# Eight-core Fourier and attention tower: two units' inverse transforms interleaved over four row groups of TensorE, their splits made 1024 columns wide, and GpSimd's jobs reordered

## The chip, the cores and the metric

The kernel runs on all 8 cores of one Trainium2 chip. Each core does the same program on its own 8 of the 64 images, and the cores exchange nothing. The metric is the device time in microseconds (us) of the slowest core.

## The reference

The reference runs a Fourier-operator network with four layers on 64 images of 64x64, and then two token blocks (attention and a mixture of experts). What the change touches is the Fourier part:

```
for i in range(L):                      # L = 4
    x1 = fourier_layer(h, fw[i])        # rfft2, 12+12 x 12 modes mixed, irfft2
    x1 = jax.nn.relu(conv1x1(x1, w1_w[i], w1_b[i]))
    x1 = conv1x1(x1, w2_w[i], w2_b[i])
    h = h + x1
h = conv1x1(h, q1_w, q1_b)
h = jax.nn.relu(h)
h = conv1x1(h, q2_w, q2_b)
```

The kernel keeps h as a spectrum of the few modes used. In each layer it mixes the modes, goes back to the image for the relu, and transforms forward again.

## The kernel before

There is no scheduler: each engine has a program written out by hand, executed in order, and engines wait for one another on counting semaphores. Per layer `l` there are two parts.

*Spectral part.* Sum of spectra (`d_product`, `lift`), transposes, mode mixing (`mix`), back to channels (`to_channels`, `w1_mix`), and the split of the result into a high and a low float16 half (`y_split`). Between these, TensorE gets the head's products of the layer before (`q_product(l - 1, ...)`, through `fill`), or multiplications by zero in layer 0 (`keep_warm`).

*Transform part.* The 32 channels are eight *units* of four channels, two units to a *pair*. For each pair `t_product` makes the inverse transform along x into the two-bank tile `bank_t`. ScalarE copies it to float16 (`t_h`, line 848) and VectorE subtracts to get the rest (`t_l`, line 958). For each unit `u_product` makes the inverse transform along y from these halves: six steps of two matmuls, each with 32 rows of contraction and 512 columns. A unit has two of the four 32-row groups of the array (even units groups 0 and 1, odd units groups 2 and 3), and two banks: U for even units, Q (in the last layer G) for odd ones. ScalarE takes the relu of each bank into `r_h` (line 891), and VectorE gets the rest `r_l` (line 1023), each in two instructions of 512 columns. A unit may overwrite its banks when `r_l` of the unit two before is done (semaphore `r_low`).

In layers 0 to 2, `g_product` transforms each unit forward along y (24 short matmuls into one of two G banks). ScalarE copies G (line 901); GpSimd splits the copy for units 0 to 5 (`g_split`, lines 351 and 353). In layer 3 `q_product` (12 matmuls of 64 rows) takes its place.

GpSimd also makes, once for each layer, the table of the head's weights (`q_split(l)`, lines 341 to 346: three operations on 128x2048), and adds the head's sums of a layer to an accumulator (`head_share(l)`, line 359). ScalarE copies these sums out of the Q banks at the start of the transform part of layers 1 and 2 (line 883, semaphore `q_out`).

TensorE's order in the transform part is: unit 0, x transform of pair 1, unit 1, g of unit 0, unit 2, x transform of pair 2, g of unit 1, unit 3, g of unit 2, and so on.

## Time and profile before

| what | value |
|---|---|
| median of 3 runs | 284.94 us (284.8 to 285.25) |
| the profiled execution | 287.88 us |
| its span on the slowest core (core 6) | 285.9 us |
| busy share of TensorE matmul, VectorE, ScalarE, GpSimd | 95%, 58%, 44%, 39% |
| stretches | layer 0 transform 40.7 to 61.4; layers 1, 2, 3 transform from 95.2, 149.8, 204.9; tokens from 230.3 |

Times below are microseconds from the start of the span of core 6, in the profiled execution. A line number (L599) is that of the listing above. PE is TensorE's matmuls, PEld its weight loads, DVE VectorE, ACT ScalarE, POOL GpSimd. The time of the execution is about 2 us longer than the span, which goes from the first to the last instruction.

### The profile page before, as it was taken

The page shows a single profiled execution, that of the slowest core. Times are in us where ns is not written, and L with a number is a line of the kernel's source. Part 1 is how long each engine was busy: PE and PEld are TensorE (multiplying, and loading weights), DVE is VectorE, ACT ScalarE, POOL GpSimd, SP SyncE. Part 2 cuts the span into 40 slices and gives each one's busy share as a digit, 9 for nine tenths or more (in the row PEclk, how much of TensorE's full clock was granted, in tenths as well). Part 3 has the DMA queues.
Part 4 walks back from the last instruction along what each step waited for, and adds up shares of the span by engine and source line. Part 5 has one row for each costly group of instructions (what it writes and reads, how often), then busy time and mean ns, then how long its engine had stood idle before and what let it go on. Part 6 is the DMA issues. An engine that isn't in the chain of part 4 may idle for free.

```text
span 285.9 us, 7252 instructions; the slowest of 8 cores (278.2 to 285.9 us)
## 1 busy us (share of the span) xinstructions
PE 271.3 (95%) x3115; PEld 183.3 (64%) x3115; DVE 166.3 (58%) x371; ACT 127.2 (44%) x241; POOL 111.4 (39%) x95
## 2 busy tenths in 40 slices
PE   8999899999999999999999989999999988999892
PEld 4779855668876565779846648797544345466452
DVE  5072658755446567372556673537375476787784
ACT  2042657742346568241648661445254441370240
POOL 5000069699400699300009999930000012173113
PEclk9999999999999999999999999999999989799999
DMA  6999700000180000000710000000000000000000
GB/s 142 318 289 357 224 1 2 3 2 2 37 284 14 2 2 2 2 0 2 236 59 1 3 2 3 2 2 0 2 0 2 0 0 2 0 3 0 0 2 18
DMA packets 3365, 14.50 MB, mean 51 GB/s; under 512 B 905, under 2 KB 1094, under 8 KB 3206
## 3 DMA queue, kind: packets, MB, share of 16 engines
q1 hardware_dynamic: 3248, 13.94, 15.5%
q8 instruction: 25, 0.41, 0.6%
q10 hardware_dynamic: 86, 0.09, 0.1%
q14 instruction: 6, 0.05, 0.1%
HBM read 13.91 MB, written 0.13 MB: 49 GB/s over the span
## 4 chain that ended last, share of the span: by engine, by line
PE 76%; DVE 13%; POOL 4%; ACT 3%; issue 2%; DMA 1%; DVEq 0%; ACTq 0%; POOLq 0%
PE bank_q L637 14%; DVE y_split L1005 6%; PE bank_u L599 6%; PE bank_q L459 5%; PE bank_g L541 5%; PE bank_q L599 4%; PE bank_u L541 4%; PE bank_t L576 4%; PE bank_g L615 3%; PE bank_g L512 3%; PE bank_t L541 3%; PE bank_t L650 2%; PE bank_g L599 2%; DVE r_l L1023 2%; PE bank_u L512 2%
## 5 line engine op out<-in xcount | busy, mean ns | idle before, releaser
L341 POOL TENSOR_TENSOR q_full<-pack_rest,q_w_spread 128x2048 f32<-128x2048 f32 x4 | 14.8, 3710 | 87.3 <-PE bank_q L637 53.9
L1023 DVE SCALAR_TENSOR_TENSOR r_l<-bank_u,r_h 128x512 f16<-128x512 f32 x32 | 20.6, 686 | 22.7 <-ACT r_h L891 22.6
L409 POOL TENSOR_TENSOR s_block_diagonal<-s_block_diagonal,minus_half 128x2 f32<-128x2 f32 x8 | 5.6, 696 | 58.3 <-DVE s_block_diagonal L1071 58.3
L459 PE MATMUL bank_q<-zeros 128*128 128x512 f16 x75 | 25.3, 472 | 0.9 <-DVE zeros L950 0.9
L637 PE MATMUL bank_q<-r_h,q_h 64*128 64x512 f16 x128 | 25.8, 380 | 0.0
L637 PE MATMUL bank_q<-r_l,q_h 64*128 64x512 f16 x128 | 25.5, 376 | 0.0
L637 PE MATMUL bank_q<-r_h,q_l 64*128 64x512 f16 x128 | 25.5, 376 | 0.0
L891 ACT ACTIVATE r_h<-bank_u 128x512 f16<-128x512 f32 x32 | 17.4, 595 | 15.7 <-PE bank_u L599 15.7
L958 DVE TENSOR_TENSOR t_l<-bank_t,t_h 128x1024 f16<-128x1024 f32 x16 | 19.6, 1225 | 7.4 <-ACT t_h L848 5.7
L615 PEld LDWEIGHTS bank_g<-pack_half,r_h 128*128 128x128 f16 x384 | 16.1, 96 | 6.8 <-issue 3.8
L576 PEld LDWEIGHTS bank_t<-pack_half,y_split 112*128 112x128 f16 x256 | 14.4, 98 | 8.8 <-issue 6.4
L615 PE MATMUL bank_g<-pack_half,r_l 128*128 128x48 f16 x192 | 17.7, 183 | 1.8 <-DVE r_l L1023 1.3
L576 PE MATMUL bank_t<-pack_half,y_split 112*128 112x128 f16 x256 | 17.9, 220 | 1.4 <-DVE y_split L1005 1.4
L615 PE MATMUL bank_g<-pack_half,r_h 128*128 128x48 f16 x384 | 18.9, 183 | 0.2
L848 ACT ACTIVATE t_h<-bank_t 128x1024 f16<-128x1024 f32 x16 | 16.4, 1026 | 5.6 <-PE bank_t L576 5.6
L353 POOL TENSOR_TENSOR gs_l<-mode_products,gs_h 128x384 f16<-128x384 f32 x18 | 18.0, 1000 | 1.4
L1023 DVE SCALAR_TENSOR_TENSOR r_l<-bank_q,r_h 128x512 f16<-128x512 f32 x24 | 15.4, 683 | 4.2 <-ACT r_h L891 4.2
L615 PEld LDWEIGHTS bank_g<-pack_half,r_l 128*128 128x128 f16 x192 | 15.0, 96 | 2.6 <-DVE r_l L1023 2.5
L599 PE MATMUL bank_u<-t_h,pack_half 32*128 32x512 f16 x128 | 16.6, 377 | 0.0
L346 POOL TENSOR_TENSOR q_l<-q_full,q_h 128x2048 f16<-128x2048 f32 x4 | 16.3, 4080 | 0.3
L863 ACT ACTIVATE s_block_diagonal<-bank_t 32x384 f32<-32x384 f32 x16 | 7.7, 481 | 18.8 <-PE bank_t L523 18.6
L541 PE MATMUL bank_g<-mode_weights,s_block_diagonal 128*64 128x64 f32 x256 | 15.9, 279 | 0.0
(268 smaller groups left out, 621.8 us busy)
## 6 DMA issues: line engine op xcount, KB each, us to landing
mode_weights<-in_w_modes SPq DMA_DIRECT2D x12, 768.0 KB, 7.9
mode_weights<-in_split SPq DMA_DIRECT2D x1, 2024.0 KB, 11.2
pack_rest<-in_rest SPq DMA_DIRECT2D x1, 831.5 KB, 13.9
head_acc<-in_x_head SPq DMA_DIRECT2D x4, 128.0 KB, 12.3
pack_half<-in_half SPq DMA_DIRECT2D x1, 312.0 KB, 13.8
pack_token<-in_token SPq DMA_DIRECT2D x1, 298.0 KB, 17.4
pack_fwd<-in_fwd SPq DMA_DIRECT2D x1, 160.0 KB, 2.9
pack_first<-in_first SPq DMA_DIRECT2D x1, 134.0 KB, 3.1
```

The source lines that it names most:

```text
L353: P.tensor_tensor(y_spectrum(t, 1, n), t.g_full[n % 2], y_spectrum(t, 0, n), ALU.subtract).then_inc(gp_low, 1)
L459: mm(bank[:], t.zeros[:].broadcast_to((128, 128)), t.zeros[:].broadcast_to((128, COLS)), start=True, stop=True)
L541: last = mm(o[:, :, j], t.s_bd[:, g, j, :, 2 * x3 + p], t.modes[l % 2][:, g, j, 2 * x3 + p], start=True, stop=True)
L576: last = mm(T[:, 128 * b:128 * b + 128], t.ys[0:112, b, 8 * p:8 * p + 8].rearrange("p a n -> p (a n)"), c["inv_x_h" if i == 0 else "inv_x_ ...
L599: last = mm(u_banks(l, n)[i][:], c["inv_y_" + b][own, 128 * k:128 * k + 128], t.t1[a][own, n // 2 % 2, k], start=(step == 0), stop=(step = ...
L615: last = mm(o, t.r[a][:, n, i, 128 * q:128 * q + 128], c["fwd_y_" + b], start=(a == 0 and b == "h"), stop=(a == 1))
L637: last = mm(QB[h][:], t.q[b][half, l % 2, 2 * n + i].rearrange("p m y -> p (m y)"), t.r[a][half, n, i], start=(first and i == 0 and step = ...
L848: A(t.t1[0][:, n % 2].rearrange("p k (b x) -> p k b x", x=S), T[:].rearrange("p (b k x) -> p k b x", k=2, x=S), cp).then_inc(t_high, 1)
L891: A(t.r[0][:, n, h], u_banks(l, n)[h][:], ACT.Relu).then_inc(r_high, 1)
L958: V.tensor_tensor(t.t1[1][:, n % 2].rearrange("p k (b x) -> p k b x", x=S), T[:].rearrange("p (b k x) -> p k b x", k=2, x=S), t.t1[0][:, n ...
L1005: V.tensor_tensor(t.ys[LO:LO + ROW, b, :, 0:KY], W1_BANKS[b // 2][64 * (b % 2):64 * (b % 2) + ROW, 0:C * KY].rearrange("p (a n) -> p a n", ...
L1023: V.scalar_tensor_tensor(t.r[1][:, n, h], u_banks(l, n)[h][:], 0.0, t.r[0][:, n, h], ALU.max, ALU.subtract).then_inc(r_low, 1)
```

## The change

1. The six banks U0, U1, G0, G1, Q0, Q1 become three tiles of two banks each; the two banks of a unit lie side by side in one tile.
2. `u_product` is cut into `u_ready`, `u_step`, `u_pair_first` and `u_pair_second`. Of a pair's two units, the even one does its first three steps alone; then its last three steps alternate with the first three of the odd one, so that consecutive matmuls stand in all four row groups; the odd unit's last three steps follow after the x transform of the next pair and one g product.
3. Relu and rest of a unit are each one instruction of 1024 columns, counted once per unit.
4. `g_product` waits for the whole unit, not for each half.
5. GpSimd does, in layers 1 and 2, `head_share`, `g_split`, `q_split` of the next layer, in this order. Before, it was `q_split`, `g_split`, `head_share`.

```
-                q_split(2)
-                g_split(1)
-                head_share(1)
-                q_split(3)
-                g_split(2)
-                head_share(2)
+                for l in range(1, L - 1):
+                    head_share(l)
+                    g_split(l)
+                    q_split(l + 1)
...
+                    if n >= 2:
+
+                        pe.wait_ge(r_low, l * OG + n - 1)
...
+                def u_step(l, n, step):
+
+                    a, b, k = ((0, "h"), (0, "l"), (1, "h"))[step // 2] + (step % 2,)
+                    for i in range(2):
+                        own = slice(32 * (2 * (n % 2) + i), 32 * (2 * (n % 2) + i) + 32)
+                        last = mm(u_banks(l, n)[:, COLS * i:COLS * i + COLS], c["inv_y_" + b][own, 128 * k:128 * k + 128], t.t1[a][own, n // 2 % 2, k], start=(step == 0), stop=(step == 5))
+                    if step == 5:
+                        last.then_inc(u_ps, 1)
+
+                def u_pair_first(l, p):
+
+                    u_ready(l, 2 * p)
+                    for step in range(3):
+                        u_step(l, 2 * p, step)
+                    u_ready(l, 2 * p + 1)
+                    for step in range(3):
+                        if step == 1:
+                            pe.wait_ge(t_low, l * OG // 2 + p + 1)
+                        u_step(l, 2 * p, 3 + step)
+                        u_step(l, 2 * p + 1, step)
+
+                def u_pair_second(l, p):
+
+                    for step in range(3, 6):
+                        u_step(l, 2 * p + 1, step)
...
                     for n in range(OG):
-                        u_product(l, n)
+                        if n % 2 == 0:
+                            u_pair_first(l, n // 2)
+                        else:
+                            u_pair_second(l, n // 2)
                         if n % 2 == 0 and n // 2 + 1 < OG // 2:
                             t_product(l, n // 2 + 1)
...
-                            for h in range(2):
-                                act.wait_ge(u_ps, 2 * (l * OG + n) + h + 1)
-                                if l > 0 and h == 0:
-
-                                    act.wait_ge(q_ps, (l - 1) * OG + n + 1)
-                                A(t.r[0][:, n, h], u_banks(l, n)[h][:], ACT.Relu).then_inc(r_high, 1)
+                            act.wait_ge(u_ps, l * OG + n + 1)
+                            if l > 0:
+
+                                act.wait_ge(q_ps, (l - 1) * OG + n + 1)
+                            A(t.r[0][:, n].rearrange("p i n -> p (i n)"), u_banks(l, n)[:], ACT.Relu).then_inc(r_high, 1)
...
-                            for h in range(2):
-                                dve.wait_ge(r_high, 2 * (l * OG + n) + h + 1)
-                                V.scalar_tensor_tensor(t.r[1][:, n, h], u_banks(l, n)[h][:], 0.0, t.r[0][:, n, h], ALU.max, ALU.subtract).then_inc(r_low, 1)
+                            dve.wait_ge(r_high, l * OG + n + 1)
+                            V.scalar_tensor_tensor(t.r[1][:, n].rearrange("p i n -> p (i n)"), u_banks(l, n)[:], 0.0, t.r[0][:, n].rearrange("p i n -> p (i n)"),
+                                                   ALU.max, ALU.subtract).then_inc(r_low, 1)
```

TensorE, layer 0, before: the second pair's even unit, which comes behind the g product of unit 0 and ahead of the x transform of pair 2. `r_low` and `t_high` are the semaphores waited for.

```order
L599 MATMUL bank_u<-t_h,pack_half 128x512 [waits r_low,t_high]
L599 MATMUL bank_u<-t_h,pack_half 128x512 [waits r_low]
L599 MATMUL bank_u<-t_h,pack_half 128x512 x6
L599 MATMUL bank_u<-t_l,pack_half 128x512 [waits t_low]
L599 MATMUL bank_u<-t_l,pack_half 128x512 x3
L576 MATMUL bank_t<-pack_half,y_split 128x128 [waits t_low]
```

TensorE, the same place after the change:

```order
L597 MATMUL bank_u<-t1_h,pack_half 128x512 [waits r_low,t_high]
L597 MATMUL bank_u<-t1_h,pack_half 128x512 x5
L597 MATMUL bank_u<-t1_h,pack_half 128x512 [waits r_low,t_high]
L597 MATMUL bank_u<-t1_h,pack_half 128x512
L597 MATMUL bank_q<-t1_h,pack_half 128x512 x2
L597 MATMUL bank_u<-t1_l,pack_half 128x512 [waits t_low]
L597 MATMUL bank_u<-t1_l,pack_half 128x512
L597 MATMUL bank_q<-t1_h,pack_half 128x512 x2
L597 MATMUL bank_u<-t1_l,pack_half 128x512 x2
L597 MATMUL bank_q<-t1_h,pack_half 128x512 x2
L574 MATMUL bank_t<-pack_half,y_split 128x128 [waits t_low]
```

The wait of the odd unit for its bank (the second `r_low`, which is for unit 1, the last unit before) has moved from behind the x transform and a g product to behind the even unit's first six matmuls, and the even unit's other six matmuls stand behind it.

VectorE, layer 0, before, from the rest of unit 0 on:

```order
L1023 SCALAR_TENSOR_TENSOR r_l<-bank_u,r_h 128x512 [waits r_high] x2
L958 TENSOR_TENSOR t_l<-bank_t,t_h 128x1024 [waits t_high]
L1023 SCALAR_TENSOR_TENSOR r_l<-bank_q,r_h 128x512 [waits r_high] x2
L1023 SCALAR_TENSOR_TENSOR r_l<-bank_u,r_h 128x512 [waits r_high] x2
L958 TENSOR_TENSOR t_l<-bank_t,t_h 128x1024 [waits t_high]
```

VectorE after:

```order
L1039 SCALAR_TENSOR_TENSOR r_l<-bank_u,r_h 128x1024 [waits r_high]
L975 TENSOR_TENSOR t_l<-bank_t,t_h 128x1024 [waits t_high]
L1039 SCALAR_TENSOR_TENSOR r_l<-bank_q,r_h 128x1024 [waits r_high]
L1039 SCALAR_TENSOR_TENSOR r_l<-bank_u,r_h 128x1024 [waits r_high]
L975 TENSOR_TENSOR t_l<-bank_t,t_h 128x1024 [waits t_high]
```

The order is the same; two instructions have become one of twice the width, which waits for the whole relu.

## Rows read from the trace of the kernel before

**Rows 1.** Stretches of core 6: length, busy time by engine (count), clock, DMA.
```profile
core 6: us, PE busy (x) PEld busy (x) DVE busy (x) ACT busy (x) POOL busy (x), PEclk, DMA share, GB/s
40.70:61.36 20.66, 20.04 (x338) 12.17 (x340) 15.08 (x22) 14.19 (x26) 17.28 (x16) 1.00 0.01 3
95.22:115.96 20.74, 20.12 (x338) 12.21 (x340) 14.26 (x20) 15.14 (x28) 19.89 (x17) 1.00 0.01 2
149.97:170.84 20.87, 20.12 (x338) 12.10 (x336) 14.25 (x20) 15.07 (x28) 20.10 (x17) 1.00 0.01 3
204.95:230.30 25.35, 25.34 (x241) 10.69 (x240) 13.89 (x19) 11.51 (x19) 0.00 (x0) 1.00 0.00 1
```

**Rows 2.** Chain that ended last, layer 0 transform: start, us, engine, what.
```profile
45.21 1.40 PE bank_u L599 x12
46.61 1.00 PE bank_t L576 x16
47.60 0.60 PE bank_g L615 x24
48.21 1.40 PE bank_q L599 x12
49.61 0.71 PE bank_g L615 x24
50.32 1.40 PE bank_u L599 x12
```

**Rows 3.** Its end, between layer 0 and layer 1.
```profile
57.53 1.44 PE bank_q L599 x12
58.97 0.59 ACT r_h L891
59.57 0.02 issue
59.59 1.30 DVE r_l L1023 x2
60.89 0.05 issue
60.94 0.42 PE bank_g L615 x10
61.36 1.40 PE bank_q L637 x12
```

**Rows 4.** Timeline of PE, PEld: starts of the y transform and of zero products.
```profile
40.63 1.04 PE L599 MATMUL bank_u<-t_h,pack_half 32*128 32x512 f16 x8
42.03 1.07 PE L576 MATMUL bank_t<-pack_half,y_split 112*128 112x128 f16 x16
45.14 0.82 PE L599 MATMUL bank_u<-t_h,pack_half 32*128 32x512 f16 x6
45.13 0.54 PEld L599 LDWEIGHTS bank_u<-t_h,pack_half 32*128 32x128 f16 x8
95.15 1.04 PE L599 MATMUL bank_u<-t_h,pack_half 32*128 32x512 f16 x8
149.75 1.04 PE L599 MATMUL bank_u<-t_h,pack_half 32*128 32x512 f16 x8
```

**Rows 5.** ACT and DVE beside it, timeline of layers 0 and 1.
```profile
42.13 1.08 ACT L891 ACTIVATE r_h<-bank_u 128x512 f16<-128x512 f32 x2 [2.15 <-PE bank_u L599]
43.13 1.02 ACT L848 ACTIVATE t_h<-bank_t 128x1024 f16<-128x1024 f32 x1
41.15 0.28 DVE L1010 COPY grid_part<-bank_q 128x128 f32<-128x128 f32 x1
95.26 1.08 ACT L883 ACTIVATE d_spectrum<-bank_q 128x512 f32<-128x512 f32 x2 [2.32 <-PE bank_q L637]
106.81 0.49 ACT L901 ACTIVATE mode_products<-bank_g 128x384 f32<-128x384 f32 x1 [1.57 <-POOL gs_l L353]
```

**Rows 6.** Groups of instructions: count, busy, mean ns, idle before.
```profile
L1023 DVE SCALAR_TENSOR_TENSOR r_l<-bank_u,r_h 128x512 f16<-128x512 f32 x32 | 20.6, 686 | 22.7 <-ACT r_h L891 22.6
L891 ACT ACTIVATE r_h<-bank_u 128x512 f16<-128x512 f32 x32 | 17.4, 595 | 15.7 <-PE bank_u L599 15.7
L958 DVE TENSOR_TENSOR t_l<-bank_t,t_h 128x1024 f16<-128x1024 f32 x16 | 19.6, 1225 | 7.4 <-ACT t_h L848 5.7
L848 ACT ACTIVATE t_h<-bank_t 128x1024 f16<-128x1024 f32 x16 | 16.4, 1026 | 5.6 <-PE bank_t L576 5.6
L599 PE MATMUL bank_u<-t_h,pack_half 32*128 32x512 f16 x128 | 16.6, 377 | 0.0
```

**Rows 7.** Timeline of POOL, layer 2 into layer 3.
```profile
149.97 3.71 POOL L341 TENSOR_TENSOR q_full<-pack_rest,q_w_spread 128x2048 f32<-128x2048 f32 x1 [33.03 <-PE bank_q L637]
159.73 0.51 POOL L351 CAST gs_h<-mode_products 128x384 f16<-128x384 f32 x1
186.10 2.13 POOL L403 TENSOR_TENSOR b2hl<-mode_weights,b2hl 1x1024 f16<-1x1024 f32 x1
```

**Rows 8.** Stretches of the token part, columns as in Rows 1.
```profile
230.30:234.00 3.70, 2.66 (x19) 2.21 (x20) 2.79 (x11) 2.89 (x6) 0.13 (x1) 0.91 0.00 0
234.00:238.00 4.00, 3.73 (x14) 1.61 (x13) 2.39 (x11) 0.65 (x2) 1.27 (x2) 0.66 0.02 4
270.00:274.00 4.00, 2.73 (x21) 1.23 (x20) 2.87 (x16) 1.07 (x3) 1.52 (x3) 1.00 0.00 0
274.00:278.00 4.00, 4.00 (x25) 2.52 (x23) 3.59 (x22) 2.23 (x5) 0.00 (x0) 1.00 0.01 4
```

More of the change, by code:

```diff
@@ L237, in build_program @@
         T = ctx.enter_context(nc.psum_tensor("bank_t", [128, 2 * COLS], f32))
-        U0, U1, G0, G1, Q0, Q1 = (ctx.enter_context(nc.psum_tensor("bank_" + n, [128, COLS], f32)) for n in ("u0", "u1", "g0", "g1", "q0", "q1"))
-        T0, T1 = T[:, 0:COLS], T[:, COLS:2 * COLS]
-        LEFT, RIGHT = (T0, T1, U0[:]), (U1[:], G0[:], G1[:])
-        W1_BANKS = (T0, U1[:], T1, G0[:])
+        U, G, Q = (ctx.enter_context(nc.psum_tensor("bank_" + n, [128, 2 * COLS], f32)) for n in "ugq")
+        (T0, T1), (U0, U1), (G0, G1), (Q0, Q1) = ((x[:, 0:COLS], x[:, COLS:2 * COLS]) for x in (T, U, G, Q))
+        LEFT, RIGHT = (T0, T1, U0), (U1, G0, G1)
+        W1_BANKS = (T0, U1, T1, G0)
         MIX = (RIGHT, LEFT, RIGHT)
@@ L244, in build_program @@
         FULL = ((0, 1, 4, 6, 7), (0, 1, 2, 3))
-        HID_BANKS, Y_BANKS = (T0, T1, U0[:]), (U1, G0, G1, Q1)
+        HID_BANKS, Y_BANKS = (T0, T1, U0), (U1, G0, G1, Q1)
         UNITS = L * OG
@@ L287, in u_banks @@
             if n % 2 == 0:
-                return UB
-            return QB if l < L - 1 else GB
+                return U
+            return Q if l < L - 1 else G
         def experts_of(n):
@@ L458, in keep_warm @@
                     for _ in range(count):
-                        mm(bank[:], t.zeros[:].broadcast_to((128, 128)), t.zeros[:].broadcast_to((128, COLS)), start=True, stop=True)
+                        mm(bank, t.zeros[:].broadcast_to((128, 128)), t.zeros[:].broadcast_to((128, COLS)), start=True, stop=True)
                 pe.wait_ge(warm, 1)
@@ L577, in t_product, with u_ready @@
                     last.then_inc(t_ps, 1)
-                def u_product(l, n):
+                def u_ready(l, n):
                     pe.wait_ge(t_high, l * OG // 2 + n // 2 + 1)
@@ L590, in u_product @@
                         pe.wait_ge(wvo_sb, 2)
-                    for step, (a, b, k) in enumerate((a, b, k) for a, b in ((0, "h"), (0, "l"), (1, "h")) for k in range(2)):
-                        if step == 4:
-                            pe.wait_ge(t_low, l * OG // 2 + n // 2 + 1)
-                        for i in range(2):
-                            if step == 0 and n >= 2:
-                                pe.wait_ge(r_low, 2 * (l * OG + n - 2) + i + 1)
-                            own = slice(32 * (2 * (n % 2) + i), 32 * (2 * (n % 2) + i) + 32)
-                            last = mm(u_banks(l, n)[i][:], c["inv_y_" + b][own, 128 * k:128 * k + 128], t.t1[a][own, n // 2 % 2, k], start=(step == 0), stop=(step == 5))
-                            if step == 5:
-                                last.then_inc(u_ps, 1)
+                    if n >= 2:
[20 more added lines that the diff above has]
+                        u_step(l, 2 * p + 1, step)
                 def g_product(l, n):
@@ L612, in g_product @@
                             for a, b in ((0, "h"), (0, "l"), (1, "h")):
-                                if a == 1 and q == 0:
-                                    pe.wait_ge(r_low, 2 * (l * OG + n) + i + 1)
+                                if a == 1 and q == 0 and i == 0:
+                                    pe.wait_ge(r_low, l * OG + n + 1)
                                 last = mm(o, t.r[a][:, n, i, 128 * q:128 * q + 128], c["fwd_y_" + b], start=(a == 0 and b == "h"), stop=(a == 1))
@@ L625, in q_product @@
                         pe.wait_ge(head_w, 2)
-                    pe.wait_ge(r_low, 2 * (l * OG + (n if l == L - 1 else OG - 1) + (0 if last_unit else 1)))
+                    pe.wait_ge(r_low, l * OG + (n if l == L - 1 else OG - 1) + (0 if last_unit else 1))
                     if last_unit:
-                        pe.wait_ge(r_high, 2 * UNITS)
+                        pe.wait_ge(r_high, UNITS)
                     for i in pairs:
@@ L633, in q_product @@
                             if last_unit and a == 1:
-                                pe.wait_ge(r_low, 2 * (l * OG + n) + i + 1)
+                                pe.wait_ge(r_low, UNITS)
                             for h in range(2):
                                 half = slice(64 * h, 64 * h + 64)
-                                last = mm(QB[h][:], t.q[b][half, l % 2, 2 * n + i].rearrange("p m y -> p (m y)"), t.r[a][half, n, i],
+                                last = mm(QB[h], t.q[b][half, l % 2, 2 * n + i].rearrange("p m y -> p (m y)"), t.r[a][half, n, i],
                                           start=(first and i == 0 and step == 0), stop=(final and i == 1 and step == 2))
```

6 lines of the change are left out of this document (3 added, 3 removed).

## The prediction

> **What bounds the kernel now.** The change touches only the transform parts, so I read the stretches by engine first. The four transform parts take 20.66, 20.74, 20.87 and 25.35 us, and TensorE is busy in all but 0.6 us of each, while ScalarE and VectorE are busy 11 to 15 us [rows 1]. Then the chain of waits: in layer 0 it is TensorE without a break, and one pair of units costs 1.40 + 1.00 + 0.60 + 1.40 + 0.71 = 5.11 us (y transform, x transform, g, y transform, g) [rows 2]. Only at the end does the chain leave TensorE: relu 0.59, two rests 1.30, and 0.42 of the last g [rows 3]. So TensorE's own work sets these parts, and there is slack behind it: the bank of an odd unit is wanted again 0.71 + 1.40 + 1.00 + 0.60 = 3.71 us after that unit ended (g, even unit, x transform, g), and it is free after the relu and the rests, about 2 us.
>
> **What the edits take away.** A unit's six steps take 1.40 us, 0.233 a step [rows 2]. A step is two matmuls in two row groups, and these do run together: six matmuls span 0.82, so with 0.377 for one [rows 4, 6], three pairs start (0.82 - 0.377) / 2 = 0.22 apart. If four run together as two do, the six steps in the middle of a pair take the time of three, a gain of 0.70 per pair, 16 pairs, 11.2 us of TensorE's work.
>
> No row shows four groups at once. Lower bound of such a quad: 0.223, the spacing of pairs. Upper bound: 0.467, two steps one after the other. Eight weight loads span 0.54, so with 0.09 for one they start 0.064 apart [rows 4], and four of them want 0.26. I take 0.25, near the pair and the loads. Each 0.01 us of it is worth 3 x 4 x 4 x 0.01 = 0.48 us in all.
>
> The Trainium skill ("TensorE: Matmul & The Clock Gate", Measured speedup vs the span model) gives 3.07 times for four row tiles of 32 rows and 512 columns. On the 0.22 of a slot an estimate from that page is 4 / 3.07 x 0.22 = 0.29 for a quad, and the total below would be 1.9 us more.
>
> **What they add: a wait on the path.** The bank of the odd unit is now wanted by the matmuls in the middle. Between the end X of odd unit 2p-1 and that point TensorE has only one g (0.65, the mean of 0.60 and 0.71) and three steps (0.70): 1.35 us. The chain that frees the bank is longer. Relu of 1024 columns: the nearest row is the copy of the same size out of PSUM, 1.026; two relus in a row, 1.08, bound it above [rows 5, 6]. Rest of 1024 columns: the subtraction of that size takes 1.225; below, 1.19 is twice the 0.595 of a bare 512-column pass, above, the two rests at 1.30 [rows 3, 6]. I take 1.03 and 1.22. Handovers: y transform at 40.63, next work at 42.03, relu at 42.13, so 0.10 after TensorE is through; 0.04 to VectorE; 0.05 back [rows 3 to 5]. Sum: 0.10 + 1.03 + 0.04 + 1.22 + 0.05 = 2.44 after X. TensorE is 1.09 us early, and behind its wait stand the even unit's last steps, and with them everything.
>
> **One pair in layers 0 to 2.** Y is the end of an even unit. x transform 1.00, g 0.65, three steps 0.70: X = Y + 2.35. ScalarE in that time does relu (0.10 to 1.13), the copy `t_h` (1.10 to 2.12) and the copy of g (to 2.47), each of which starts up to 0.13 before the last one's record ends, so it is free for the next relu at X + 0.10 = 2.45. VectorE: rest 1.17 to 2.39, `t_l` to 3.53, so free at 3.52 when the relu is done. Bank free at 2.35 + 2.44 = 4.79, three quads 0.75: next Y after 5.54 us, against 5.11 now.
>
> The first interval has no g ahead of X, but there the rest waits for `t_l` (3.45 to 4.67, TensorE at 4.72): 5.47. Start: 0.70 + 0.75, and before the quads a wait that was covered: in layer 0 the grid copy (VectorE, 41.15 + 0.28, wanted at 40.63 + 0.70, so 0.10), in layers 1 and 2 the sums' copies out of Q (95.26 + 1.08 = 96.34 and 0.05 back, wanted at 95.15 + 0.70, so 0.54) [rows 4, 5]. End, after the last Y: X at 1.35, relu 1.45 to 2.48, rest 2.52 to 3.74, TensorE at 3.79, and then nearly all of the last g, 0.65, since a whole unit is waited for: 4.44. Before, 0.42 was left there [rows 3].
>
> - Layer 0: 1.55 + 5.47 + 2 x 5.54 + 4.44 = 22.54, against 20.66: +1.88.
> - Layer 1: 0.44 more for the other wait, 22.98, against 20.74: +2.24.
> - Layer 2: 22.98, against 21.02: +1.96. Its part starts on TensorE at 149.75 and ends 0.07 before the 170.84 of the stretch; the 0.28 over layer 1 is what follows.
>
> **GpSimd's order.** In layer 2 the head's table starts at 149.97 and the first split of g only at 159.73 [rows 7], and in layer 1 ScalarE waits 1.57 us for a split [rows 5]. TensorE hardly feels it, thanks to the two G banks: layer 1 costs 0.08 more than layer 0, layer 2 0.28 more. That is the whole gain, already in the sums. The table of layer 3 now falls at the start of layer 3's spectral part and delays what follows on GpSimd by three operations, 9.8 us (149.97 to 159.73); the token weights end near 198 instead of 188.23 [rows 7], and TensorE wants them after 231. Covered by over 30 us. The head's sums, now first, are two additions of 1.25 us in a time when GpSimd has no split to do.
>
> **Layer 3.** `q_product`, 1.40, stands where g stood. Now a pair is 3 x 1.40 + 1.00 + 1.40 = 6.60. After: X = Y + 1.00 + 1.40 + 0.70 = 3.10, bank free at 5.54, quads 0.75: 6.29. Sum: 1.45 + 5.47 + 2 x 6.29 + tail (X 2.10, rest done 4.54, eight matmuls left, 0.93) 5.47 = 24.97, against 25.35: -0.38. Here the wait is mostly filled, and the edit pays.
>
> **Sum.** 1.88 + 2.24 + 1.96 - 0.38 = +5.7 us. Made against the profiled execution that is 287.88 + 5.7 = 293.6. Its time stands 2.9 above the median; the parts are work that every execution has, so the same 5.7 goes on 284.94: **290.6 us**.
>
> **Rivals.**
>
> *The bank is free in time, and TensorE's saving comes through (faster).* One place: the wait ahead of the quads. It is hidden if relu and rest of a unit take 1.16 us together instead of 2.25 (1.35 less 0.19 of handovers); from about 1.82 down (5.54 - 5.11 = 0.43 less) layers 0 to 2 would break even. Then a pair costs 5.11 - 0.65, and 16 pairs bring 10.4 us less: 274.5. For it speaks only that the operations become fewer; against it that 1024 columns cost 1.026 and 1.225 in rows of 16 instructions each [rows 6]. 7 in 100.
>
> *The quads do not overlap.* Four groups go at 0.467 per quad: 0.217 x 48 = 10.4 more, 301. For it: nobody has four at once in this trace. Against it: the groups are as separate as the two that do overlap. 6 in 100.
>
> *The clock falls.* TensorE would idle some 1.1 us in 5.5, 20%. After 230.3 it works 2.66 of 3.70 us and the granted clock of the next 4 us is 0.66; after 270 it works 2.73 of 4.00 and the next clock stays 1.00 [rows 8]. So such gaps are sometimes followed by a fall. A clock of 0.66 over 4 us is 2.7 us at the lower level (1.2 GHz), and 1.36 us of work lost; once in each transform part, 4 x 1.36 = 5.4 more, 296. 12 in 100.
>
> *It does not change the path:* no gain from quads and none lost in waits would need both to cancel, as a quad of 0.13 would do; 2 in 100.
>
> **How the numbers follow.** The forecast, +5.7, has 70 in 100; what is left, 3, goes to its upper side. Its own range: quads 0.223 take off 1.3, no start waits another 1.2, so 288; quads of 0.29 and a rest at 1.30 (0.08 x 4 in each part, 1.3) add 3.2, so 294. The 80% range reaches into the clock's case: 288 to 296. A measurement of this kernel can tell about 0.2% from no change, 0.6 us. Slower by more than that: forecast, clock, no overlap and the rest, 0.91. Within it: 0.02. Faster: 0.07.
>
> **What would show it.** The chain in layers 0 to 2 should alternate between TensorE, ScalarE's relu and VectorE's rest in each pair, not only at the end; TensorE should show an idle time of 1.1 us ahead of the seventh matmul of each even unit but the first, released by `r_l`. Transform parts: 22.5, 23.0, 23.0, 25.0 us. Relus of 1024 columns at 1.03 and rests at 1.22. Twelve matmuls of the middle in 0.75. ScalarE should no longer wait for GpSimd. The granted clock in these parts should stay 1.00. Wrong would be: parts near 18 us (the wait is not there), or a middle of 1.4 us.

## The result, and the profile after

The changed kernel takes 301.57 us (median of 4 runs, 299.5 to 301.77), the kernel before 285.1 in the runs beside it: ratio 1.0531, interval [1.0432, 1.063]. It is slower, by 16.5 us in the medians and not by 5.7, and its time lies above the range of the prediction. The profiled execution took 301.45 us, its span 299.7 on core 6, against 285.9 before. (Medians here and below are over all runs of a kernel and ratios over its undisturbed ones, and of two experiments, wide instructions alone and with the early wait, the profiled execution was a disturbed one, 1.4% above the median, so that only clean parts and the places of falls are read from it.)

First the stretches of core 6, columns as in [rows 1]: transform parts of layers 0 to 3, and the spectral parts between them.

```profile
40.36:63.83 23.47, 18.59 (x339) 11.26 (x338) 14.37 (x14) 13.89 (x18) 17.62 (x16) 0.97 0.01 3
63.83:98.76 34.93, 34.63 (x418) 26.19 (x418) 16.37 (x30) 13.40 (x26) 12.42 (x7) 0.97 0.23 69
98.76:123.75 24.99, 19.71 (x339) 11.46 (x338) 13.56 (x12) 14.98 (x20) 13.56 (x15) 0.93 0.01 2
123.75:159.29 35.54, 35.23 (x420) 26.67 (x418) 16.37 (x30) 13.40 (x26) 7.43 (x3) 0.95 0.16 60
159.29:184.32 25.03, 19.73 (x339) 11.87 (x338) 13.65 (x12) 15.04 (x20) 12.77 (x15) 0.93 0.01 2
218.60:243.95 25.35, 23.46 (x240) 9.44 (x234) 13.10 (x11) 11.08 (x11) 0.00 (x0) 1.00 0.00 1
```

Then the parts of layers 0, 2 and 3 where the granted clock (the third column from the end) stayed at 1.00, on core 2:

```profile
40.66:63.78 23.12, 18.25 (x337) 10.94 (x337) 14.36 (x14) 13.90 (x18) 17.26 (x16) 1.00 0.01 3
156.59:180.11 23.52, 18.25 (x338) 10.95 (x337) 13.56 (x12) 14.98 (x20) 12.79 (x15) 1.00 0.01 2
214.21:239.71 25.50, 23.64 (x241) 9.58 (x240) 13.10 (x11) 11.09 (x11) 0.00 (x0) 1.00 0.01 1
```

Against [rows 1] TensorE's busy time in the part of layer 0 has fallen from 20.04 to 18.25 us, by 1.8 of the 2.6 that the overlap promised (four pairs at 0.65), and the part has grown from 20.66 to 23.12: TensorE now idles 4.9 us of it. Parts at a clock of 1.00 I call *clean*. They are 23.13, 23.52, 23.52 and 25.50 (that of layer 1 is clean on core 4, for one), against 20.66, 20.74, 21.02 and 25.40: 2.47 + 2.78 + 2.50 + 0.10 = 7.85 us more.

The other half is the clock. On core 6 layer 0's part is 0.34 over clean, the spectral part behind it 1.07 (33.86 is clean), layer 1's part 1.47, the spectral part behind it 1.69 (33.85 is clean), layer 2's part 1.51: 6.08 together. 7.85 + 6.08 is 13.9, against the 13.8 by which the spans differ (start and token stretches make up the rest). It is not the same on each core. Core 2 lost 1.6 in these five stretches. Cores 0 and 5 lost 4.6 in layer 0 alone. The whole part of core 5, and pieces of it:

```profile
36.56:64.33 27.77, 23.84 (x338) 13.91 (x338) 14.55 (x14) 14.23 (x18) 17.84 (x16) 0.75 0.01 2
40.00:44.00 4.00, 2.66 (x44) 1.29 (x42) 2.91 (x3) 1.80 (x3) 3.92 (x2) 0.81 0.00 0
44.00:48.00 4.00, 4.00 (x52) 3.00 (x46) 1.79 (x2) 2.48 (x3) 1.72 (x4) 0.50 0.00 0
52.00:56.00 4.00, 4.00 (x52) 3.00 (x46) 1.68 (x2) 2.48 (x3) 0.00 (x0) 0.50 0.01 4
```

The clock is at its lower level (0.50, 1.2 GHz) from about 42.5 on for some 14 us: in the 27.77 us of the part the mean is 0.75. The fall came within the wait of 0.88 us ahead of the second pair's quads (42.2 to 43.1; a *quad* is four matmuls in the four row groups); ahead of the first g TensorE had waited 0.46. At half clock TensorE is busy all the time, which hides the waits: whoever reads busy shares alone sees nothing wrong.

The slowest core is not the one that lost most. Core 1 lost 7.9 us by falls and its span is 295.4, core 6 lost 6.1 and its span is 299.7, since layer 0 begins at 35.4 on core 1 and at 40.4 on core 6. The kernel before has such differences too: its spans of 278.2 to 285.9 go with starts of layer 0 from 33.7 to 40.6, and its layers take the same time on all cores within 0.1 us a stretch.

The chain that ended last, layer 0 on core 6 (start, us, what), answers to [rows 2] and [rows 3]:

```profile
42.17 1.03 ACT r_h L908
43.21 0.02 issue
43.23 1.23 DVE r_l L1039
44.45 1.13 DVE t_l L975
45.59 1.14 DVE r_l L1039
46.73 0.14 issue
46.86 0.39 PE bank_u L597 x2
...
51.14 1.24 DVE r_l L1039
52.38 0.14 issue
```

It is no longer TensorE without a break. From the end of a pair's even unit it goes through that unit's relu, then through VectorE without a gap (rest of the even unit, the subtraction `t_l`, rest of the odd unit), and comes back to TensorE only for the middle of the next pair. The timeline of TensorE at the second of these places:

```profile
50.72 0.82 PE L597 MATMUL bank_u<-t_h,pack_half 32*128 32x512 f16 x6
52.52 0.39 PE L597 MATMUL bank_u<-t_h,pack_half 32*128 32x512 f16 x2 [0.98 <-DVE r_l L1039]
52.52 0.39 PE L597 MATMUL bank_q<-t_h,pack_half 32*128 32x512 f16 x2
52.73 0.39 PE L597 MATMUL bank_u<-t_l,pack_half 32*128 32x512 f16 x2
52.75 0.38 PE L597 MATMUL bank_q<-t_h,pack_half 32*128 32x512 f16 x2
52.95 0.39 PE L597 MATMUL bank_u<-t_l,pack_half 32*128 32x512 f16 x2
52.97 0.38 PE L597 MATMUL bank_q<-t_h,pack_half 32*128 32x512 f16 x2
53.27 1.07 PE L574 MATMUL bank_t<-pack_half,y_split 112*128 112x128 f16 x16
```

Quads follow each other every 0.21 to 0.22 us, and each is four matmuls of 0.39 that run together. The wait ahead of them is 0.98. And the page's groups, relu and rest, against [rows 6]:

```profile
L1039 DVE SCALAR_TENSOR_TENSOR r_l<-bank_u,r_h 128x1024 f16<-128x1024 f32 x16 | 19.6, 1225 | 39.8 <-ACT r_h L908 39.8
L908 ACT ACTIVATE r_h<-bank_u 128x1024 f16<-128x1024 f32 x16 | 16.4, 1023 | 33.9 <-PE bank_u L597 33.9
```

Their durations are those forecast (1.22 and 1.03). The 1024-column form saves each engine a little work (rests 19.6 us against 20.6, relus 16.4 against 17.4) and gives it away in when the first half may be used. TensorE's waits in layer 1 (us in total, times, longest):

```profile
PE bank_u L597 <- DVE r_l L1039: 2.8, 3, 1.0
PE bank_g L630 <- DVE r_l L1039: 1.4, 2, 1.0
PE bank_u L597 <- ACT d_spectrum L901: 0.5, 1, 0.5
PE bank_g L630 <- ACT r_h L908: 0.5, 1, 0.5
```

Three waits ahead of the quads of the later pairs, 0.9 to 1.0 each, one of 0.5 ahead of the first quads and one of 0.4 to 0.5 ahead of the first g, and behind the last unit 0.5 and 1.0.

### The profile page after: what moved, and what is told of

Same layout as the page of the kernel before. It is cut to its first block, busy times and chain, and to the rows that moved or that the text cites. A ratio compares the mean times of both kernels' runs of the same rounds, so it can differ in the third digit from the quotient of the medians.

```text
span 299.7 us, 7188 instructions; the slowest of 8 cores (293.0 to 299.7 us)
## 1 busy us (share of the span) xinstructions
PE 269.8 (90%) x3115; PEld 181.2 (60%) x3115; DVE 163.3 (55%) x339; ACT 126.0 (42%) x209; POOL 111.4 (37%) x95
## 4 chain that ended last, share of the span: by engine, by line
PE 66%; DVE 23%; ACT 7%; issue 3%; POOL 1%; DVEq 0%; ACTq 0%
PE bank_q L652 13%; DVE r_l L1039 10%; PE bank_q L457 6%; DVE y_split L1022 6%; ACT r_h L908 6%; PE bank_u L597 5%; PE bank_g L539 5%; PE bank_u L539 4%; DVE t_l L975 3%; PE bank_g L510 3%; PE bank_t L539 2%; PE bank_t L665 2%; PE bank_g L630 2%; PE bank_t L574 2%; PE bank_u L510 2%
## 5 line engine op out<-in xcount | busy, mean ns | idle before, releaser
L1039 DVE SCALAR_TENSOR_TENSOR r_l<-bank_u,r_h 128x1024 f16<-128x1024 f32 x16 | 19.6, 1225 | 39.8 <-ACT r_h L908 39.8
L908 ACT ACTIVATE r_h<-bank_u 128x1024 f16<-128x1024 f32 x16 | 16.4, 1023 | 33.9 <-PE bank_u L597 33.9
L597 PE MATMUL bank_u<-t_h,pack_half 32*128 32x512 f16 x128 | 19.5, 382 | 10.4 <-DVE r_l L1039 9.2
L652 PE MATMUL bank_q<-r_h,q_h 64*128 64x512 f16 x128 | 26.6, 392 | 0.9 <-DVE r_l L1039 0.9
L652 PE MATMUL bank_q<-r_l,q_h 64*128 64x512 f16 x128 | 26.3, 388 | 0.3 <-DVE r_l L1039 0.3
L652 PE MATMUL bank_q<-r_h,q_l 64*128 64x512 f16 x128 | 26.5, 391 | 0.0
L359 POOL TENSOR_TENSOR head_acc<-head_acc,d_spectrum 128x512 f32<-128x512 f32 x4 | 5.0, 1264 | 51.7 <-ACT d_spectrum L901 51.7
L975 DVE TENSOR_TENSOR t_l<-bank_t,t_h 128x1024 f16<-128x1024 f32 x16 | 19.5, 1218 | 6.3 <-ACT t_h L866 6.3
L630 PE MATMUL bank_g<-pack_half,r_h 128*128 128x48 f16 x384 | 19.6, 186 | 0.5 <-ACT r_h L908 0.5
L574 PE MATMUL bank_t<-pack_half,y_split 112*128 112x128 f16 x256 | 18.8, 226 | 1.4 <-DVE y_split L1022 1.4
L866 ACT ACTIVATE t_h<-bank_t 128x1024 f16<-128x1024 f32 x16 | 16.4, 1023 | 6.4 <-PE bank_t L574 6.4
L597 PEld LDWEIGHTS bank_u<-t_h,pack_half 32*128 32x128 f16 x128 | 5.3, 92 | 22.7 <-issue 20.3
L351 POOL CAST gs_h<-mode_products 128x384 f16<-128x384 f32 x18 | 9.0, 502 | 26.4 <-ACT mode_products L918 26.4
```

Source lines behind the costliest of these rows:

```text
L574: last = mm(T[:, 128 * b:128 * b + 128], t.ys[0:112, b, 8 * p:8 * p + 8].rearrange("p a n -> p (a n)"), c["inv_x_h" if i == 0 else "inv_x_ ...
L597: last = mm(u_banks(l, n)[:, COLS * i:COLS * i + COLS], c["inv_y_" + b][own, 128 * k:128 * k + 128], t.t1[a][own, n // 2 % 2, k], start=(s ...
L630: last = mm(o, t.r[a][:, n, i, 128 * q:128 * q + 128], c["fwd_y_" + b], start=(a == 0 and b == "h"), stop=(a == 1))
L652: last = mm(QB[h], t.q[b][half, l % 2, 2 * n + i].rearrange("p m y -> p (m y)"), t.r[a][half, n, i], start=(first and i == 0 and step == 0 ...
L866: A(t.t1[0][:, n % 2].rearrange("p k (b x) -> p k b x", x=S), T[:].rearrange("p (b k x) -> p k b x", k=2, x=S), cp).then_inc(t_high, 1)
L908: A(t.r[0][:, n].rearrange("p i n -> p (i n)"), u_banks(l, n)[:], ACT.Relu).then_inc(r_high, 1)
```

## The experiments

In each, *clean* parts are read as above; a ratio is against the kernel before, with its 95% interval. The kernel before ran again beside each group of experiments, with medians from 285.1 to 287.3, so a difference between medians of two groups is uncertain by about 2 us.

### Zero products in every wait

`fill_gap` puts 128x512 products of zeros, which nothing reads, ahead of each wait, and the wait for `t_low` ahead of those that write the bank of the x transform; the rest is the changed kernel.

```
...
+                    if p or l:
+                        pe.wait_ge(t_low, l * OG // 2 + p + 1)
+                        fill_gap(1 if l == L - 1 else 4 if p else 2, T0)
                     u_ready(l, 2 * p + 1)
...
+                            if n == OG - 1:
+                                fill_gap(3, T0)
...
                     if l < L - 1:
+                        fill_gap(4, T0)
                         g_product(l, OG - 1)
```

> The changed kernel, with products of zeros (128x512, into the x transform's bank or a G bank that is free) put into TensorE's waits: 2 ahead of the first quads of layers 1 and 2, 4 ahead of those of each later pair (1 in layer 3), 3 ahead of the first g, 3 and 4 ahead of the last two. They take 0.22 us each and end about when the wait does. Theory A (the clock falls because TensorE idles): granted clock 1.00 in the transform parts and the spectral parts behind them on all cores, transform parts 23.1, 23.5, 23.5, 25.5 us, median near 293 (285.1 + 7.9, the clean sum). Theory B (matmuls in four row groups at once draw the clock down): falls as in the changed kernel, median near 301. What the fills cost themselves if a wait is shorter than they are: up to 0.3 us a part.

Measured: 294.73 us, 1.0272 [1.0217, 1.0327], with the clock at 1.00 in all parts of all eight cores.

```profile
36.52:59.70 23.18, 22.95 (x360) 12.70 (x360) 14.36 (x14) 13.89 (x18) 17.72 (x16) 1.00 0.01 3
```

With more work for TensorE the kernel is 7 us faster than the changed one. What is left, +7.8 us over the kernel before beside it (286.91), is the clean loss (7.85, and 8.6 in this kernel, where the fill makes layer 3's part 0.64 longer). So the slowdown has two parts of about one size: waits, and the clock that falls because of them. The quads all stand in this kernel, so they alone do not bring the clock down.

### The early wait alone

The kernel before, in which an even unit waits after three of its steps for the bank that the odd unit will want. No quads, no wide instructions.

```
+                        if step == 3 and n % 2 == 0 and n >= 2:
+                            pe.wait_ge(r_low, 2 * (l * OG + n))
```

> The kernel before with one wait added: even unit 2p (p > 0) waits after its first six matmuls for the rest of unit 2p-1, which it doesn't need. No quads, no wide splits, GpSimd as before. The wait falls 1.35 us after unit 2p-1 ended and opens about 2.15 after it, 0.8 us of idle TensorE in 9 pairs, nearly none in layer 3: clean time +7 us, 292. Theory A (idle time draws the clock): granted clock falls in the transform parts here too, median 294 to 300. Theory B (quads draw it): clock 1.00, median 292. That the placing of the wait costs nothing: 285.

Measured: 292.33 us, 1.0213 [1.0159, 1.0266]; parts 22.99 in layers 0 to 2 and 25.65, +6.8 us (5.4 in the medians). The waits here are shorter than in the changed kernel, and the clock stayed at 1.00 in the parts of every core. Of the two theories of the expectation that is the outcome of the second, by which the quads draw the clock down; wide instructions with the early wait, below, decide against it.

```profile
PE bank_u L601 <- DVE r_l L1025: 1.8, 3, 0.7
```

One moved wait costs the greater part of the clean loss by itself.

### The 1024-column relu and rest alone

The changed kernel with the units' order and GpSimd's order of before.

```
...
-                        if n % 2 == 0:
-                            u_pair_first(l, n // 2)
-                        else:
-                            u_pair_second(l, n // 2)
+                        u_product(l, n)
```

> The wide splits alone: units of six steps in the order of before, GpSimd in the order of before, relu and rest 1024 columns each. TensorE's work is that of before, the bank is wanted 3.7 us after a unit's end and free after 2.5, so no wait in the middle; but each g waits for a whole unit. Expected: +0.7 at the end of each of layers 0 to 2 and up to 0.3 in the middle of each, layer 3 +0.3: median 287 to 288.5, clock 1.00. If the wide splits are the costly part of the change (rival), 293 and more.

Measured: 292.91 us, 1.0214 [1.0157, 1.0271]. Clean parts 21.62, 21.80, 21.80 and 26.22, +3.6. The time is nearer to the rival's 293 than to the 287 to 288.5 expected. The expectation missed the clock: it falls behind the ends of the parts, where TensorE waits 0.5 us for the whole relu and 1.0 for the whole rest. Behind layer 1 this happened on all eight cores, and in the other runs too the mean clock of most cores is 0.964 to 0.975, where the kernel before mostly has 0.974 to 0.993. The spectral part there (core 0) takes 35.11 for 33.86:

```profile
115.67:150.78 35.11, 34.80 (x419) 26.12 (x418) 16.37 (x30) 13.44 (x26) 0.00 (x0) 0.96 0.19 60
```

So the width costs something even where nobody waits for the banks: at the end of each part, twice, once in the wait and once in the clock behind it.

### GpSimd's order alone

The kernel before with the loop `head_share(l)`, `g_split(l)`, `q_split(l + 1)`, as the diff of the change has it.

> GpSimd's order of after alone. Layer 2's transform part goes from 21.02 to 20.7, layer 1's stays 20.74; median 284.8, within the noise of no change. ScalarE's waits of 1.6 and 1.8 us for GpSimd's split in layers 1 and 2 should be gone. If the reordering hurts (the rival: the token weights come late, or GpSimd's table beside the spectral part slows VectorE), 286 and more.

Measured in 10 runs: 285.52 us, 0.9962 [0.993, 0.9994]; parts 20.66 in layers 0 to 2 and 25.40, so -0.44. The order is worth what it did in layers 1 and 2, and nothing comes due later (the spectral part ahead of layer 3 takes 34.10, as before).

### The change with halves

The changed kernel, with relu and rest in two instructions of 512 columns and counted twice.

```
...
-                            A(t.r[0][:, n].rearrange("p i n -> p (i n)"), u_banks(l, n)[:], ACT.Relu).then_inc(r_high, 1)
+                            for h in range(2):
+                                A(t.r[0][:, n, h], u_banks(l, n)[:, COLS * h:COLS * h + COLS], ACT.Relu).then_inc(r_high, 1)
...
```

> The changed kernel with relu and rest in halves of 512 columns again, each counted and waited for as before; quads and GpSimd's order stay. The chain that frees a bank shortens from 2.44 to about 2.1 us and the last g overlaps its own rests: transform parts near 21.7, 22.3, 22.3, 24.0 us, +2.4 us in all against the kernel before, 287.5 at clock 1.00. Theory 'the width of the splits is half of the clean loss': this. Rival 'the early wait alone makes the loss': parts stay above 22.8 and 25. Clock: TensorE still idles 0.9 us ahead of the quads, as long as with the early wait alone, where the clock stayed; the waits at the end of a layer are short again. If the waits at the end draw the clock, it stays 1.00; if those of the middle do, it falls.

Measured: 291.91 us, 1.0148 [1.0085, 1.0212]. Clean parts 22.07, 22.45, 22.45 and 24.03, +3.2. But the clock fell in the middles, on all cores, where TensorE still waits three times, 1.4 and twice 0.8 us, and no longer behind the ends, where the wait is 0.4. Core 6, layer 1 and what follows:

```profile
92.77:117.18 24.41, 20.98 (x338) 12.52 (x336) 14.20 (x20) 15.33 (x28) 12.13 (x15) 0.86 0.01 2
117.18:151.04 33.86, 33.55 (x419) 25.88 (x418) 16.43 (x31) 13.42 (x26) 8.96 (x3) 1.00 0.17 63
```

The width is 7.85 - 3.18 = 4.7 of the clean loss.

### The middle one by one

The changed kernel, where the even unit's last six matmuls all stand ahead of the odd unit's first six, so that no quad is written.

```
+                    pe.wait_ge(t_low, l * OG // 2 + p + 1)
+                    for step in range(3, 6):
+                        u_step(l, 2 * p, step)
                     for step in range(3):
-                        if step == 1:
-                            pe.wait_ge(t_low, l * OG // 2 + p + 1)
-                        u_step(l, 2 * p, 3 + step)
                         u_step(l, 2 * p + 1, step)
```

> The changed kernel with the same matmuls in another order: behind the wait the even unit's last three steps come first, then the odd unit's first three, instead of turn by turn. If TensorE starts matmuls strictly in program order, only two groups are at work at a time: middle 1.3 us instead of 0.65, the even unit's end as early as now, the parts up to 0.65 us a pair longer where TensorE is waited for, 2 to 8 us in all, 303 to 309. If a matmul of an idle row group starts while earlier ones of other groups queue (as the trace of the changed kernel suggests in the first pair of layer 3, where the odd unit's matmuls start beside the even unit's first steps), the middle takes 0.65 us in this order too and the time is that of the changed kernel, 301.

Measured: 298.19 us, 1.0395 [1.0323, 1.0467]; clean parts 22.99, 23.38, 23.38 and 25.41. It isn't slower than the changed kernel, and its clean parts are even 0.1 us shorter each. The timeline of TensorE says why:

```profile
105.53 0.39 PE L597 MATMUL bank_u<-t_h,pack_half 32*128 32x512 f16 x2 [0.83 <-DVE r_l L1039]
105.56 0.39 PE L597 MATMUL bank_q<-t_h,pack_half 32*128 32x512 f16 x2
105.75 0.39 PE L597 MATMUL bank_u<-t_l,pack_half 32*128 32x512 f16 x2
105.78 0.38 PE L597 MATMUL bank_q<-t_h,pack_half 32*128 32x512 f16 x2
```

The Q matmuls, written behind all of the U ones, start 0.03 us after the first of these: their row groups are idle, and they go ahead. So this kernel did not take the quads away, and could not price them; the one two below does.

### Fill only at the ends, and only in the middles

The first experiment in two halves: the calls of `fill_gap` at `n == OG - 1` and ahead of the last g, or those in and ahead of the middles.

> The changed kernel with zero products only in the two waits at the end of layers 0 to 2 (3 and 4 of them). If only the waits at a layer's end draw the clock down: 1.00 everywhere, near 293.5. If those in the middle do too: falls in the middle of parts on some cores, as in the changed kernel (42 to 58 us on two cores), 296 to 300.

> The changed kernel with zero products only ahead of the quads and ahead of the first g; the end of a layer as in the changed kernel. If the waits at the end are enough to draw the clock down (as with the wide splits alone, where it fell behind them): falls at the turn to the spectral part, clock 0.96 there, 296 to 298. If it takes the waits in the middle: clock 1.00, 293.5.

Measured: 298.45 us, 1.0385 [1.033, 1.044], and 297.21 us, 1.0351 [1.0289, 1.0413]. With the ends filled the falls are in the parts and the spectral parts are clean; with the middles filled it is the reverse, but for up to 0.3 us that a fall takes of the end of a part. Core 0 of each, layer 0 and what follows:

```profile
35.53:63.30 27.77, 25.19 (x345) 14.54 (x345) 14.55 (x14) 14.22 (x18) 17.85 (x16) 0.75 0.01 2
63.30:97.15 33.85, 33.54 (x420) 25.88 (x418) 16.38 (x30) 13.40 (x26) 12.76 (x7) 1.00 0.23 71
```

```profile
38.34:61.63 23.29, 21.70 (x353) 12.16 (x353) 14.37 (x14) 13.89 (x18) 17.84 (x16) 0.99 0.01 3
61.63:96.93 35.30, 34.99 (x418) 26.29 (x418) 16.37 (x30) 13.42 (x26) 12.65 (x7) 0.96 0.22 68
```

Either place is enough to bring the clock down, and each half of the fill gives back a part (3.1 and 4.4 of the 6.8 us).

### Wide instructions and the early wait, no quads

The kernel with wide instructions alone, and in it the early wait.

```
+                        if step == 3 and n % 2 == 0 and n >= 2:
+                            pe.wait_ge(r_low, l * OG + n)
```

> The kernel before with the wide splits and the early wait together (unit 2p waits after its first six matmuls for the rest of unit 2p-1), no quads, GpSimd's order of before: what the changed kernel has in waits, without matmuls in four row groups. The bank opens 2.6 us after the odd unit's end, wanted after 1.35: 1.2 us of idle TensorE per pair and, unlike the changed kernel, no time given back. Clean parts near 25.2 us in layers 0 to 2 and 27 in layer 3: about +15 us, 300, if the clock holds. Theory A (TensorE's idle time draws the clock, the quads have no part in it): clock falls in the middle of the parts as in the changed kernel, 303 to 308. Theory B (it takes quads): clock 1.00 in the middle of the parts, falls at most behind the ends as with the wide splits alone.

Measured: 311.83 us, 1.0861 [1.0786, 1.0937], more than expected. Clean parts 24.61 in layers 1 and 2 and 27.28, some +13 in all (layer 0 was clean on no core; by the difference of 0.39 between layers 0 and 1 of the changed kernel, an estimate, it would be 24.2); and the clock fell far. Core 2 in layer 1, core 0 in layer 0:

```profile
96.14:120.75 24.61, 20.55 (x338) 11.90 (x338) 13.65 (x12) 15.11 (x20) 20.56 (x17) 1.00 0.01 2
37.18:68.99 31.81, 28.90 (x339) 16.20 (x338) 14.65 (x14) 14.31 (x18) 19.77 (x17) 0.67 0.01 2
```

In its other runs too the mean granted clock of the cores is 0.916 to 0.961, against 0.974 to 0.993 in the kernel before. Two things follow. The quads are no cause of the falls, which come as well where no four groups run together. And the four kernels with the early wait give the quads' worth, from clean parts: with halves 6.8 without them and 3.2 with them, with wide instructions 13 and 7.85. The kernels with quads also have GpSimd's new order, worth 0.44 by itself; less that, the quads earn some 3 to 5 us on the path, of the 11.2 that they were to take from TensorE's work.

### The wait filled with work that is there: a new order

The kernel with halves, in which the x transform of the next pair and a delayed g (that of the unit two before) stand ahead of a pair, and the pair's y transform is unbroken.

```
...
+                    for p in range(OG // 2):
+                        if p + 1 < OG // 2:
+                            t_product(l, p + 1)
+                        if p > 0:
+                            product(l, 2 * p - 2)
+                        u_pair_first(l, p)
+                        u_pair_second(l, p)
+                        if p > 0:
+                            product(l, 2 * p - 1)
...
```

Between the end of an odd unit and the matmuls that want its bank there are now a g, the x transform, another g and three steps: 0.65 + 1.00 + 0.65 + 0.70 = 3.0 us instead of 1.35. ScalarE and VectorE take `t_h`, `t_l` ahead of the relu and rest, and G one unit later than before.

> Quads kept, the wait given time: TensorE's order of a pair is x transform of the next pair, g of the even unit before, first three steps, quads, last three steps, g of the odd unit before; ScalarE and VectorE do the x transform's copy and rest ahead of the even unit's relu, splits in halves of 512, G's copy one unit later; GpSimd as in the changed kernel. If the loss is the place of the wait and not the quads themselves, TensorE has 2.8 us between a unit's end and the wait for its bank instead of 1.35: transform parts near 19.4, 19.7, 19.7 and 23.6 against 20.66, 20.74, 21.02 and 25.4, clock 1.00, median 280, below both kernels. Rival: TensorE's in-order work is not what sets the parts any more and ScalarE or VectorE (4.0 and 3.6 us of 4.7 a pair) hold them at 20.7 or more: 285.

Measured: **278.56 us, 0.9696 [0.9638, 0.9754]**: faster than the kernel before (287.34 beside it), by 8.8 us, and than the changed one, by 23. Core 1, layer 0 and the spectral part behind it:

```profile
42.54:60.58 18.04, 15.87 (x322) 10.12 (x320) 14.02 (x20) 13.88 (x26) 13.33 (x14) 1.00 0.01 3
60.58:95.45 34.87, 34.56 (x437) 26.79 (x434) 16.50 (x31) 14.32 (x28) 15.35 (x9) 1.00 0.22 69
```

The x transform of pair 1 (1.00) now stands before the first y transform and is counted in the stretch before (34.87 for 33.86), so the parts are to be read as 19.04, and layer 3's 21.49 as 22.49: -8.2 in all. TensorE's waits left in a part of layers 0 to 2 are one of up to 0.9 us for `t_l`, three of up to 0.5 for copies of G and one of 0.3 for a bank, and the clock stays at 1.00 in all parts of all cores.

### The new order without quads, and with wide instructions

The same kernel with each unit's six steps unbroken (U, product, Q, product), and the same kernel with relu and rest 1024 columns wide.

```
...
+                        for n in (2 * p, 2 * p + 1):
+                            u_ready(l, n)
+                            for step in range(6):
+                                if step == 4:
+                                    pe.wait_ge(t_low, l * OG // 2 + p + 1)
+                                u_step(l, n, step)
+                            if p > 0:
+                                product(l, n - 2)
...
```

> The new order (x transform of the next pair first, its copy and rest ahead of the relu, G's copy one unit later, halves, GpSimd as in the changed kernel) without quads: each unit does its six steps in one go, with a g product between the two units of a pair, so that their row groups don't meet. If the quads are what the new order gains from, TensorE's work is again 5.11 us a pair and the time that of the kernel before less GpSimd's 0.3: 284 to 286. If the gain was in the order of the other engines, it stays at 279 to 281.

> The new order with quads and with relu and rest of 1024 columns as in the changed kernel. If the width costs through the latency of the chain and not through the engines' busy time, it costs here too: about 1.7 us in each of layers 0 to 2 and 1.2 in layer 3, 284 to 286 with the clock at 1.00. If the new order gives the wide chain time enough (rival): 279.

Measured in 10 runs each: 284.99 us, 0.9962 [0.9932, 0.9993], and 284.01 us, 0.9929 [0.9895, 0.9963]. From clean parts they gain 2.6 and 3.0 us where the full version gains 8.2. (In the medians, against 285.76 beside them, it is 0.8 and 1.8; what takes the rest in the other stretches is not shown.) So with the bank's chain covered, quads are worth 5.6 us and halves 5.2; each alone is worth little. The reading, argued from the busy times and not tested apart: without quads TensorE's own work is the bound (busy 18.0 of 19.0 us in a part), and with wide instructions the chain through ScalarE and VectorE still costs time. In that kernel the clock also fell, behind layer 0 on three cores (36.3 for 34.85) and in it on a fourth (20.3 for 19.5).

## Why the prediction was wrong, by its own steps

- **The clock: the step that failed.** The sum puts the clock at nothing: it "should stay 1.00" in these parts. As a rival it had 12 in 100, argued from gaps that are sometimes followed by a fall [rows 8] and priced as one fall of 1.36 us in each of the four transform parts, 5.4 in all. In the profiled execution each core showed falls. They cost 1.6 us on core 2, 6.1 on core 6 and 7.9 on core 1, and 6.8 by the fill (301.57 less 294.73). That the rival's 5.4 is near this is partly luck: no core fell in layer 3, up to 1.7 us went in one spectral part behind a transform part, which the prediction left out, and up to 4.6 in one part. It missed that a part holds three waits of that kind, and two more, 1.45 us together, behind its last unit, each of them an occasion; and that a fall can hold for 14 us (cores 0 and 5), not 2.7.
- **What bounds the kernel, and the wait that takes the place of the saving: right in size, by another route.** TensorE idles 0.88 to 1.01 us ahead of the quads in layers 0 to 2 (forecast 1.09) and 0.52 for the sums' copies in layers 1 and 2 (forecast 0.54). But the chain does not pass the x transform, the g and the end of the odd unit, as the forecast adds it up. It passes the even unit's relu and three operations of VectorE in a row, 3.60 of the 5.65 us of a pair (48.78 to 52.38). The prediction had the odd unit's relu done at 3.52 and VectorE free at 3.53, so the sum came out the same by either route; that is luck as to the route.
- **The terms of a part: each some 0.5 to 0.6 us short, 1.7 in the three together.** Forecast 22.54, 22.98, 22.98; measured 23.13, 23.52, 23.52. The handover from VectorE to TensorE is 0.14 us where the bank is waited for, not the 0.05 of [rows 3], and it comes in each of the four pairs. A pair took 5.65 instead of 5.54: 0.09 of it is this. The rest lies at the start (0.95 us from the start of the part to its first quads, for 0.80), in the first interval (5.55 for 5.47) and in the tail.
- **Quads: the size was right.** From the first quad to the x transform 0.75 us (52.52 to 53.27), as forecast with 0.25 a quad, though the quads themselves start 0.21 to 0.22 apart, at the lower bound. The time alone would have misled here: 301.57 is what the prediction gives for quads that do not overlap (301), and for that they would have to be 0.467 apart. The estimate from the Trainium skill ("TensorE: Matmul & The Clock Gate", Measured speedup vs the span model), 0.29, is not borne out by this trace.
- **Relu and rest 1024 columns wide: durations right** (1.023 and 1.225), but the prediction didn't ask what the halves would have done. The experiment with halves puts 4.7 of the 7.85 us on the width: with two halves the rest of one runs beside the relu of the other, and the chain behind a unit is shorter.
- **GpSimd's order: right** in kind (nothing due later: the last token weights are ready at 209.3 on core 6, and the token part begins at 245.0), 0.44 us instead of 0.28.
- **Layer 3: a near miss.** 25.50, +0.10 against a forecast of -0.38, by the same handovers and a tail that waits for the whole rest.

Clean, then, +7.85 stands for a forecast +5.7. With it alone the time would have been about 293 us, inside the range; the clock took it out.

What stays open: why a fall came on one core and not on the next in the same layer, with the same instructions and waits. The runs show which waits it follows (below), not what decides it from core to core. And the parts and the falls account for the 13.8 us between the two profiled executions, not for the 16.5 between the medians: the profiled execution of the kernel before stood 2.9 above its median. How many falls the executions without a profile had is not shown.

## What to carry to other kernels

Before moving a wait forward, count the work that stands between the release of the resource and its new use, and compare it with the whole chain that frees it, on both other engines; here 1.35 us against 2.44. Give the saving of an overlap only to a schedule that first fills this wait: the same quads and halves that lose 3.2 us in one order of the products gain 8.2 in another. And a repeated wait on TensorE is to be priced twice, once as the wait and once as the granted clock behind it, on every core, as the slowest one counts.

## What the runs showed of the hardware

**Matmuls of idle row groups go ahead of earlier ones.** In the experiment with the middle one by one, Q matmuls started 0.03 us after the first U ones, where three steps in order would have put them 0.65 later. The same can be seen in the changed kernel at the start of layer 3, where the second tile is G:

```profile
218.43 0.39 PE L597 MATMUL bank_u<-t_h,pack_half 32*128 32x512 f16 x2
218.46 0.39 PE L597 MATMUL bank_g<-t_h,pack_half 32*128 32x512 f16 x2
218.66 0.38 PE L597 MATMUL bank_u<-t_h,pack_half 32*128 32x512 f16 x2
218.68 0.38 PE L597 MATMUL bank_g<-t_h,pack_half 32*128 32x512 f16 x2
```

The even unit's first three steps are written ahead of all G matmuls, and the first G pair starts with the first U pair. The Trainium skill ("TensorE: Matmul & The Clock Gate", The mechanism) states that matmuls start and end in program order; the starts of these records say otherwise, and the measurement decides. Their ends are modelled, so nothing is said of those.

**Short waits, none over 1.5 us, were followed by the lower clock.** TensorE's waits in a transform part, in kernels where the clock fell in it or behind it: three of 0.88 to 1.01 us and two behind the last unit, 1.45 together (the change; with the middle one by one the three are 0.8 to 0.9); the three or the two alone (the halves of the fill, wide instructions alone); one of 1.4 and two of 0.8 (halves). No core fell with three of up to 0.7 and one of 0.4 (the early wait alone), nor with one of up to 0.9 and four shorter ones, 2.1 together (the new order). The border between the two is not sharp: in the new order with wide instructions layer 0 has one of 0.9 and five of up to 0.7 (2.3 together), and with these same waits the clock fell on core 2 and not on core 0; with 0.6 for the 0.9, in layers 1 and 2, it fell on no core. Products of zeros in the waits kept the clock at 1.00. By falls a transform part of the changed kernel lost 0.2 to 4.6 us, and a spectral part up to 1.7.
